# Convolution block with sign activations: block statistics of 24 blocks aggregated in two batches, first blocks loaded as halves

### What is the reference?

```python
def _gn(v, G=32, eps=1e-5):                       # group norm, 8 channels per group
    g = v.reshape(B_, G, C_ // G, H_, W_)
    m = jnp.mean(g, axis=(2, 3, 4), keepdims=True)
    s = jnp.var(g, axis=(2, 3, 4), keepdims=True)
    return ((g - m) / jnp.sqrt(s + eps)).reshape(v.shape)

def _L0_conv_ref(x, bn_gamma, bn_beta, conv_w, conv_b, beta_conv_b):
    mean = jnp.mean(x, axis=(0, 2, 3), keepdims=True)
    var = jnp.mean(jnp.square(x - mean), axis=(0, 2, 3), keepdims=True)
    xn = (x - mean) * lax.rsqrt(var + EPS) * bn_gamma + bn_beta
    t = jnp.sign(xn)
    xc = jnp.clip(xn, -1.0, 1.0)
    c_sum = jnp.sum(xc * t, axis=1, keepdims=True)
    c_cnt = jnp.sum(jnp.abs(t), axis=1, keepdims=True)
    y = conv3x3(t, conv_w) + conv_b
    beta_map = (conv3x3(c_sum, ones) + beta_conv_b) / (conv3x3(c_cnt, ones) + beta_conv_b)
    return y * beta_map

# x: (16, 256, 56, 56) float32; 256 channels in and out
out = x + _L0_conv_ref(_gn(x), ...)
```

### Which lines change?

Blocks 2 to 25 (images 14 to 3) write their `bn_stats` into `r`, which is not used yet at that time, in place of `st`, and get no `bn_aggr`. In place of 24 of them, `together` runs twice, inside blocks 18 (for 16 blocks) and 26 (for 8 blocks): five chained VectorE operations over 14 means or squares per block, and two short ones that write `mv`. Each `bn_stats` leaves a count, a mean and a sum of squares for its even and for its odd elements; `together` reads every third element of that. Blocks 0 and 1 are loaded as two halves each and read in pieces of 392, and the weights are queued behind block 3 in place of block 1. The scale of the weights comes after block 9 (was 7), the count row after block 13 (was 11).

```diff
@@ -35,6 +35,9 @@
 
 TERMS = tuple((ci, digits, dx) for ci in range(CT) for dx in (1, 0, 2) for digits in range(2))
 PIECES = 7
+GROUPED = (3, 7, 15)
+TOGETHER_AT = {18: (7, 15), 26: (3, 7)}
+AGGREGATES = 2 * 4 + 2 * 2
 PIECE = H * W // PIECES
 
 LAST_PARTS = ((0, N // 2), (N // 2, N))
@@ -91,6 +94,12 @@
         ab = sb("ab", [P, 2, 2, CT])
 
         spare = ssum[:, :]
+        r_flat = r[:, :, :].rearrange("p c f -> p (c f)")
+        in_group = (GROUPED[2] - GROUPED[0]) * CT * PIECES * 6
+        in_dev = (GROUPED[2] - GROUPED[1]) * CT * PIECES * 2
+        group_stats = r_flat[:, 0:in_group].rearrange("p (m c j t) -> p m c j t", c=CT, j=PIECES, t=6)
+        group_dev = r_flat[:, in_group:in_group + in_dev]
+        group_sums = r_flat[:, in_group + in_dev:in_group + in_dev + 2 * NI * CT].rearrange("p (k b) -> p k b", k=2)
         tmp = spare[:, 0:8 * NI * CT].rearrange("p (k s) -> p k s", k=8)
         bnv = spare[:, 8 * NI * CT:8 * (NI + 1) * CT].rearrange("p (k c) -> p k c", k=8)
 
@@ -108,6 +117,7 @@
         w_in = [sem(f"w_in{c}") for c in range(CT)]
         vec_in, cst_in = sem("vec_in"), sem("cst_in")
         x_in = [sem(f"x_in{g}") for g in range(G4)]
+        half_in = [[sem(f"half_in{c}{h}") for h in range(2)] for c in range(CT)]
         s_in = [[sem(f"s_in{a}{c}") for c in range(CT)] for a in range(2)]
         y_out = [sem(f"y_out{g}") for g in range(G4)]
         last_out = [sem(f"last_out{k}") for k in range(2)]
@@ -189,11 +199,14 @@
                 first = (HR - 1) * W * h
                 sp.dma_start(xb[:, g % 2, h], src[g % 2, :, first:first + XR * W]).then_inc(x_in[g], 16)
 
-            stat_load(0)
-            stat_load(1)
+            for c in range(CT):
+                for h in range(2):
+                    sp.dma_start(y[:, 2 * c + h], x_v[NI - 1, c, h]).then_inc(half_in[c][h], 16)
+            stat_load(2)
+            stat_load(3)
             for c in range(CT):
                 sp.dma_start(wt[:, c], w_v[:, c].rearrange("p (a b o) -> p a b o", a=3, b=3)).then_inc(w_in[c], 16)
-            for k in range(2, 2 * NI - 2):
+            for k in range(4, 2 * NI - 2):
                 stat_load(k)
             for c in range(CT):
                 sp.wait_ge(stats_read, 2 * NI - 5 + c)
@@ -508,7 +521,7 @@
 
             pe.wait_ge(cst_in, 16)
             grouped = cst[:, C_GROUP:C_GROUP + P]
-            pe.wait_ge(aggr_done, 2 * NI)
+            pe.wait_ge(aggr_done, AGGREGATES)
             nc.tensor.matmul(csum[:, 0:NI * CT], grouped, mv[:, :, :, 0].rearrange("p n c -> p (n c)"),
                              start=True, stop=True).then_inc(grp, 1)
             nc.tensor.matmul(acc[:, 0, 0, 0:NI * CT], grouped, mv[:, :, :, 1].rearrange("p n c -> p (n c)"),
@@ -619,17 +632,50 @@
                 m, a, c = stat_image(k)
                 dve.wait_ge(stats_read, k + 1)
                 nc.vector.memset(mark[:, a, c:c + 1], 0.0)
-                nc.vector.bn_aggr(mv[:, m, c, :], st[:, a, c] if k >= 2 * NI - 2 else st[:, a, c, 0:PIECES])\
+                nc.vector.bn_aggr(mv[:, m, c, :], st[:, a, c] if k < 2 or k >= 2 * NI - 2 else st[:, a, c, 0:PIECES])\
                   .then_inc(aggr_done, 1)
 
+            def together(lo, hi):
+
+                count, parts = CT * (hi - lo), 2 * PIECES
+                of = group_stats[:, lo - GROUPED[0]:hi - GROUPED[0]].rearrange("p m c j (t s) -> p (m c) (j t) s", s=3)
+                dev = group_dev[:, 0:count * parts].rearrange("p (b j) -> p b j", j=parts)
+                sums, squares = group_sums[:, 0, 0:count], group_sums[:, 1, 0:count]
+                to = lambda k: mv[:, lo:hi, :, k].rearrange("p m c -> p (m c)")
+                dve.wait_ge(stats_read, CT * (NI - lo))
+                chain(nc.vector.tensor_reduce(sums, of[:, :, :, 1], AX.X, ALU.add))
+                chain(nc.vector.scalar_tensor_tensor(
+                    out=dev, in0=sums[:, :, None].to_broadcast([P, count, parts]), scalar=-1.0 / parts,
+                    in1=of[:, :, :, 1], op0=ALU.mult, op1=ALU.add))
+                chain(nc.vector.tensor_tensor(dev, dev, dev, ALU.mult))
+                chain(nc.vector.scalar_tensor_tensor(out=dev, in0=dev, scalar=float(PIECE // 2), in1=of[:, :, :, 2],
+                                                     op0=ALU.mult, op1=ALU.add))
+                chain(nc.vector.tensor_reduce(squares, dev, AX.X, ALU.add))
+                nc.vector.tensor_scalar(to(0), sums, 1.0 / parts, None, ALU.mult).then_inc(aggr_done, 1)
+                nc.vector.tensor_scalar(to(1), squares, 1.0 / (H * W), None, ALU.mult).then_inc(aggr_done, 1)
+
             def statistics(k):
 
                 m, a, c = stat_image(k)
-                dve.wait_ge(s_in[a][c], 16 * (k // 4) + 16)
+                grouped = GROUPED[0] <= m < GROUPED[2]
+                dve.wait_ge(s_in[a][c], 16 * (k // 4) + (16 if k % 4 > 1 else 0))
                 for j in range(PIECES):
-                    ins = nc.vector.bn_stats(st[:, a, c, j], stat_buffer(a, c)[:, j * PIECE:(j + 1) * PIECE])
-                    if j == 1 and k:
+                    to = group_stats[:, m - GROUPED[0], c, j] if grouped else st[:, a, c, j]
+                    ins = nc.vector.bn_stats(to, stat_buffer(a, c)[:, j * PIECE:(j + 1) * PIECE])
+                    if j == 1 and not GROUPED[0] <= stat_image(k - 1)[0] < GROUPED[2]:
                         aggregate(k - 1)
+                    if j == 1 and k in TOGETHER_AT:
+                        together(*TOGETHER_AT[k])
+                ins.then_inc(stats_read, 1)
+
+            def first_statistics(c):
+
+                for h in range(2):
+                    dve.wait_ge(half_in[c][h], 16)
+                    for j in range(4):
+                        ins = nc.vector.bn_stats(st[:, 1, c, 4 * h + j], y[:, 2 * c + h, j * N:(j + 1) * N])
+                        if c == 1 and h == 0 and j == 1:
+                            aggregate(0)
                 ins.then_inc(stats_read, 1)
 
             def last_statistics(c):
@@ -643,7 +689,9 @@
                             aggregate(k - 1)
                 ins.then_inc(stats_read, 1)
 
-            for k in range(8):
+            for c in range(CT):
+                first_statistics(c)
+            for k in range(2, 10):
                 statistics(k)
 
             dve.wait_ge(wall, 1)
@@ -654,7 +702,7 @@
             chain(nc.vector.tensor_scalar(scl[:, :], scl[:, :], 2.0 ** 14, None, ALU.mult))
             nc.vector.tensor_scalar(mxb[:, :], mxb[:, :], 2.0 ** -14, None, ALU.mult).then_inc(wrow, 1)
             nc.vector.memset(hsum[:, 0, 0:1], 0.0).then_inc(wscale, 1)
-            for k in range(8, 12):
+            for k in range(10, 14):
                 statistics(k)
             dve.wait_ge(scale_ready, 1)
             chain(nc.vector.tensor_copy(inv_s[:, :], box[:, 0:CT]))
@@ -665,7 +713,7 @@
             chain(nc.vector.tensor_scalar(rcount[:, :], cst[0:H, C_COUNT:C_COUNT + W], float(C), bb[0:H, :],
                                           ALU.mult, ALU.add))
             chain(nc.vector.reciprocal(rcount[:, :], rcount[:, :]))
-            for k in range(12, 2 * NI - 2):
+            for k in range(14, 2 * NI - 2):
                 statistics(k)
             for c in range(CT):
                 last_statistics(c)
@@ -689,7 +737,7 @@
                 chain(nc.vector.scalar_tensor_tensor(out=s, in0=t, scalar=1.5, in1=s,
                                                      op0=ALU.add, op1=ALU.mult))
 
-            dve.wait_ge(aggr_done, 2 * NI)
+            dve.wait_ge(aggr_done, AGGREGATES)
             dve.wait_ge(grp, 1)
             chain(nc.vector.tensor_tensor(d, mean, csum[:, 0:NI * CT], ALU.subtract))
             nc.vector.tensor_tensor(d2, d, d, ALU.mult).then_inc(dev_ready, 1)
```

### Where does the old version spend its time?

One profiled execution on the slowest core, in us unless ns is written; L12 is line 12 of the kernel. 1 busy time (PEld: TensorE's weight loads), 2 busy tenths in 40 slices (PEclk: granted clock), 3 DMA queues, 4 the chain that ended last, 5 costly groups with the idle time before them and its releaser, 6 DMA issues. The chain is left out here.

```text
span 948.0 us, 12800 instructions
## 1 busy us (share of the span) xinstructions
PE 787.4 (83%) x4718; PEld 464.2 (49%) x4718; DVE 790.3 (83%) x1240; ACT 587.7 (62%) x472; POOL 141.2 (15%) x160
## 2 busy tenths in 40 slices
PE   2100003999999999999999999999999999999996
PEld 2100002555555555555555555555555555555553
DVE  4999997979879797979797979797979797979764
ACT  2043105796777777777777868686868686868410
POOL 0089300001111111111111111111111110101021
PEclk9655556999999999999999999999999999999998
DMA  9999972258978797969696969696969696968587
GB/s 361 428 402 378 418 291 71 74 207 239 281 201 283 173 309 167 314 165 303 169 309 166 305 169 302 175 282 188 285 193 287 185 289 190 280 167 208 134 237 239
DMA packets 43362, 232.76 MB, mean 246 GB/s; under 512 B 10448, under 2 KB 10576, under 8 KB 39248
## 3 DMA queue, kind: packets, MB, share of 16 engines
q0 software_dynamic: 18144, 101.16, 41.2%
q1 hardware_dynamic: 24432, 131.25, 38.4%
q10 hardware_dynamic: 768, 0.12, 0.1%
HBM read 180.73 MB, written 51.79 MB: 245 GB/s over the span
## 5 line engine op out<-in xcount | busy, mean ns | idle before, releaser
L540 PE MATMUL acc<-V,U 128*128 128x385 f16 (+1 forms) x4608 | 771.0, 330 | 18.4 <-DVE V L753 12.6
L540 PEld LDWEIGHTS acc<-V,U 128*128 128x128 f16 x4608 | 449.5, 98 | 333.9 <-issue 13.3
L427 ACT ACTIVATE sn<-acc,inv_s 128x784 f32<-128x784 f32 x128 | 116.8, 913 | 203.4 <-PE acc L540 200.2
L325 POOL DMA_DIRECT2D y<-x x63 | 53.9, 856 | 720.0 <-DVE y L818 706.5
L818 DVE SCALAR_TENSOR_TENSOR y<-y,vec,bmap 128x1568 f32<-128x1568 f32 (+1 forms) x65 | 117.5, 1810 | 0.4
L406 ACT ACTIVATE r<-xb,ab 128x1568 f32<-128x1568 f32 x64 | 106.5, 1690 | 6.7 <-DVE ssum L760 3.1
L385 ACT ACTIVATE u<-xb,ab 128x1624 f16<-128x1624 f32 x64 | 110.5, 1730 | 0.1
L395 ACT ACTIVATE T<-u 128x1680 f16<-128x1680 f16 x60 | 95.6, 1594 | 5.1 <-DVE D L746 5.0
L397 ACT ACTIVATE T<-T 128x1568 f16<-128x1568 f16 x60 | 90.6, 1511 | 1.9
L512 PE MATMUL csum<-mv,cst 128*128 128x32 f32 x2 | 0.6, 396 | 94.9 <-DVE mv L622 94.9
L746 DVE TENSOR_TENSOR D<-T 128x1568 f16<-128x1568 f16 x64 | 62.3, 974 | 18.1 <-ACT T L397 18.0
(11 more groups left out here) (92 smaller groups left out, 392.8 us busy)
## 6 DMA issues: line engine op xcount, KB each, us to landing
xb<-x SPq DMA_DIRECT2D x64, 812.0 KB, 6.4
y<-x POOLq DMA_DIRECT2D x63, 784.0 KB, 9.2
out<-y POOLq DMA_DIRECT2D x63, 784.0 KB, 9.3
y<-x SPq DMA_DIRECT2D x16, 1568.0 KB, 8.1
bmap<-map_rows SPq DMA_DIRECT2D x32, 784.0 KB, 5.9
xb<-x SPq DMA_DIRECT2D x14, 1568.0 KB, 8.4
V<-w_t SPq DMA_DIRECT2D x2, 1152.0 KB, 14.5
out<-y SPq DMA_DIRECT2D x2, 392.0 KB, 2.4
```

The source lines that it names most:

```text
L427: nc.scalar.activation(sn[:, b, half], acc[:, b, :, 0:N], ACT.Copy, scale=inv_s[:, b:b + 1])\
L540: last = nc.tensor.matmul(by_row(acc[:, g % 2, bank, 0:N])[:, :, lo:hi], U[:, ci, digits, k, dx, co * P:(co + 1) * P], by_row(V[:, a, ci, ...
```

### How fast was the old version?

| what | value |
|---|---|
| time, median of 3 runs | 950.4 us (949.73 to 950.79) |
| profiled execution | 950.02 us, span 948.0 us |
| TensorE busy | 787.4 us (83%) |
| VectorE busy | 790.3 us (83%) |
| TensorE's wait for the last aggregation (L512) | 94.9 us |
| bn_stats of L630 | 210 of 600 ns |
| bn_aggr, L622 | 32 of 338 ns |
| DMA in the statistics, 22 to 46 us | 429 GB/s |

### Faster or slower?

Run time went up by 0.54%.

The changed kernel takes 955.15 us (955.10 to 955.49) against 949.78 us (949.57 to 950.79) of the kernel before in the same session: 5.4 us more, ratio 1.0054 with an interval of 1.0043 to 1.0065. The profiled execution has a span of 953.7 us, before 948.0.

A forecast was written before the change was run, and what follows sets the result against it. VectorE was taken to bound the kernel until the last aggregation, TensorE waiting. Its net saving of 1.7 us, plus 0.3 at block 4, less 0.5 of load waits, gave 1.5 us: 948.9 us, range 947.2 to 950.6.

The forecast's parts named there:

- the price of the first batch: VectorE, batch of 16 blocks: five chained operations over 224 elements, some 0.42 us each, with the closing ones 2.3 us.
- the price per element: VectorE float32 operations in the batches: about 0.16 us plus 1.04 ns per element.
- the batch of 8, as forecast: VectorE, batch of 8 blocks: five operations over 112 elements, some 0.31 us each, with the closing ones 1.75 us.
- The gain of the aggregations: VectorE behind the start of block 4: 23 aggregations with their memsets go, 0.25 us each, 5.75 us saved.
- the new order of the first loads: Halves and later weights move VectorE's idle time from before block 2 to before block 4; gain at most 0.3 us.
- VectorE would then wait for loads: From block 4, VectorE needs 3.65 us per block against 3.74 of load: 0.09 us wait in six blocks, 0.5 in all.
- The way named as the strongest to a slower kernel: Reading every third element doubles the batches' cost to 8.1 us, ending at 952.9 us; slower kernel given 0.08.

### Why was the prediction wrong?

The forecast was 948.9 us, a gain of 1.5 us; the kernel took 955.15 us and lost 5.4. What failed is the price of the first batch on VectorE; two smaller terms were off as well.

**The main cause: the batch of 16 blocks runs while GpSimd works on the weights.** Block statistics of 24 blocks are turned into means and variances in two batches, of 16 and of 8 blocks, by short chained operations on VectorE. The prediction priced the five float32 operations of the first at 0.42 us each, with the closing ones 2.3 us, from operations of VectorE that were traced when GpSimd stood still. In the changed kernel the batch took 7.26 us, as each of its operations with two inputs in SBUF, and one small scaling, was held until GpSimd's operation of 1.8 us or more had ended. With that batch moved six blocks later, behind GpSimd's last operation, it took 2.44 us and the kernel 950.64 us (the kernel before 950.04 in the same session): 4.8 us of the 5.4 are this one meeting. With the batch left in place but its sums and deviations in PSUM, so that no operation had two inputs in SBUF (the results of those operations went to PSUM as well), it took 2.95 us beside a GpSimd that worked on undisturbed, and the kernel 951.53 us. So the step that failed is the term for the first batch, 2.3 us forecast and 7.26 measured; the price per element was right where nothing interfered (2.44 us, and 1.75 us for the batch of 8, as forecast).

The Trainium skill states the rule, in "SBUF — State Buffer", section "Who interferes with whom": VectorE's second read port is GpSimd's only one, an operation with two SBUF inputs (beside a GpSimd operation that reads SBUF) or in a two-port mode holds it exclusively, and whichever comes second waits until the first has ended. The traces here agree: 1.88 and 1.94 us for operations of 0.39 and 0.45, and no wait with one of the inputs in PSUM. The same section says that a `tensor_reduce` never contends on this chip, and the two in the batch took 0.44 and 0.39 us in the middle of GpSimd's work.

The kernel before had shown it in one row. Its multiplication of two elements by 8 took 0.70 us, where scalings of that size later take 0.17; it began at 64.48 us and ended at 65.18, and GpSimd's operation of that time began at 63.35 and took 1.80 us, so it ended at 65.15:

```profile
63.35 1.80 POOL L311 TENSOR_TENSOR V<-V 128x768 f32<-128x768 f32 x1
...
149.60 0.17 DVE L711 TENSOR_SCALAR ssum<-ssum 128x2 f32<-128x2 f32 x1
```

**The gain of the aggregations was mis-sized.** An aggregation and its small memset were priced at 0.25 us, from the start of the aggregation to the next `bn_stats`. Two blocks take 7.80 us with and 7.37 us without: 0.21 us each, 4.91 us for 23 in place of 5.75. Without it the fourteen pieces of two blocks start 0.527 us apart on average, against the 0.521 us that was read over seven: in the kernel before, the first piece behind an aggregation is followed by the next after 0.49 us (31.30 to 31.78 us), so part of the 0.25 us is made up there.

**A term was left out: the two-element scaling.** The change shifts this multiplication against GpSimd's operations; it held VectorE up by 1.48 us in place of 0.62.

**What held.** That the new order of the first loads (blocks 0 and 1 as halves, the weights later) only moves VectorE's idle time was right: with the order alone, and one aggregation per block as before, the last aggregation lay at 143.74 to 144.16 us in three traces, against 144.20. The whole time of that kernel, though, was 950.4 to 953.0 us with a median of 952.2, and the excess of a traced long execution lay mostly in the products; that this order gives or costs almost nothing holds for the statistics, not for that kernel as a whole. That VectorE would then wait for loads by about 0.5 us was near: one wait of 0.36 us, and 0.31 us in the starts of blocks 4 to 9, which fit shorter ones.

**The way named as the strongest to a slower kernel** was that reading every third element doubles the cost of both batches. The kernel did get slower, but not that way: the batch of 8 reads with the same stride and cost the 1.75 us forecast for it. The wait for GpSimd was not among the ways named.

Even without that meeting there was no gain left to be had in this form: with both batches late and the loads in their old order the kernel took 949.95 us against 950.04, as 4.91 us of aggregations saved pay for 4.22 us of batches and 0.87 us of the scaling. Of the 5.4 us lost, the statistics ending later make 5.10. Of the 0.3 us beyond, some 0.2 lie in the first 72 products, from their start to the next 15.70 us (163.42 to 179.12) in place of 15.48 (158.32 to 173.80), with a granted clock of 0.85 of full speed on average in place of 0.91; the rest is not accounted for.

### What carries over to other kernels?

Before putting work on VectorE, look at what GpSimd does in that very stretch, and take the prices from rows of such a stretch: a chain of short operations with two SBUF inputs cost there not its own time but up to one GpSimd operation per link (1.19 to 1.94 us for operations of 0.39 to 0.45). Either place it where GpSimd is idle (2.44 us for the batch of 16), or give it operands in PSUM (2.95 us with one copy more). The price of an operation that runs inside a pipelined row of others is the difference of two long stretches with and without it, not the gap in front of its neighbour.

### What did the runs show of the hardware that was not expected?

- The meeting of the two engines is paid again in every link: GpSimd's operations follow each other closely, and each two-input operation of VectorE in the batch of 16, and one scaling, came to lie behind the next of them (1.19, 1.88, 1.94 and 1.27 us), while GpSimd's own grew from 1.81 to 1.91, 1.94 and 2.04 us. `bn_stats` is not affected: in the changed kernel two blocks took 7.37 us beside GpSimd (79.96 to 87.33) and 7.37 us when it was done (109.35 to 116.72, but for the first 0.56 us).
- With only the loads in another order, seven of ten executions took 951.5 to 953.0 us and three 950.4 to 950.7, against 949.5 to 950.5 for the kernel before. In a traced long one TensorE's granted clock fell, after an idle time of 2.0 us, to a mean of 0.71 over 5 us; in a traced short one with the same idle time it stayed at full speed.
